# The inner rows of eight experts as one list of eleven chunks of 128

**Trace summary.** One profiled execution on the slowest core, in us unless ns is written; L12 is line 12 of the kernel. 1 busy time (PEld: TensorE's weight loads), 2 busy tenths in 40 slices (PEclk: granted clock), 3 DMA queues, 4 the chain that ended last, 5 costly groups with the idle time before them and its releaser, 6 DMA issues. The chain is left out here.

```text
span 1709.2 us, 24812 instructions
## 1 busy us (share of the span) xinstructions
PE 1373.5 (80%) x8103; PEld 1014.9 (59%) x8103; DVE 861.2 (50%) x2064; ACT 677.5 (40%) x1655; POOL 214.8 (13%) x598
## 2 busy tenths in 40 slices
PE   6576779997886775666669999997289999999967
PEld 3354456775353762444448865554257878888756
DVE  5577745555667565799955421111333332332234
ACT  4577723332612324567633322211133333333323
POOL 0000000000035200000001200000213434333110
PEclk9889979997979787689888999999589999999988
DMA  8211102100000001211116401111500000000000
GB/s 282 87 55 54 37 27 88 61 27 1 0 1 0 1 0 49 84 45 47 47 66 265 186 16 31 31 35 34 194 1 1 1 1 1 0 0 1 1 1 25
DMA packets 36704, 80.55 MB, mean 47 GB/s; under 512 B 4617, under 2 KB 17673, under 8 KB 35089
## 3 DMA queue, kind: packets, MB, share of 16 engines
q1 hardware_dynamic: 35088, 75.33, 12.6%
q0 software_dynamic: 1536, 4.20, 0.7%
HBM read 64.02 MB, written 15.50 MB: 47 GB/s over the span
## 5 line engine op out<-in xcount | busy, mean ns | idle before, releaser
L357 PE MATMUL bank<-ident,layer_attention_work 128*128 128x128 f32 x640 | 143.9, 330 | 88.1 <-DVE layer_attention_work L476 81.9
L357 PEld LDWEIGHTS bank<-ident,layer_attention_work 128*128 128x128 f32 x640 | 80.2, 160 | 151.1 <-ACT layer_attention_work L420 72.8
L430 ACT ACTIVATE layer_attention_work<-bank 128x128 f16<-128x128 f32 (+3 forms) x256 | 111.8, 437 | 90.9 <-PE bank L367 89.8
L470 DVE TENSOR_REDUCE layer_attention_work<-bank 128x1 f32<-128x128 f32 (+3 forms) x256 | 125.2, 489 | 43.0 <-PE bank L350 37.6
L420 ACT ACTIVATE layer_attention_work<-bank,layer_attention_work 128x128 f32<-128x128 f32 (+3 forms) x256 | 134.2, 524 | 21.9 <-DVE layer_attention_work L470 21.4
L2483 PEld LDWEIGHTS bank<-layer_attention_kv,layer_attention_probs 128*128 128x128 f32 x1024 | 133.2, 191 | 16.1 <-issue 5.2
L2532 ACT ACTIVATE layer_attention_probs<-bank 128x512 f32<-128x512 f32 x128 | 76.4, 597 | 159.0 <-PE bank L2472 156.4
L2483 PE MATMUL bank<-layer_attention_kv,layer_attention_probs 128*128 128x129 f32 x1024 | 135.6, 276 | 1.9 <-DVE layer_attention_o_tok L2589 1.6
L2472 PE MATMUL bank<-layer_attention_qT,layer_attention_kT 128*128 128x512 f32 x384 | 129.7, 446 | 1.4 <-DVE layer_attention_kT L2575 1.4
L476 DVE TENSOR_TENSOR layer_attention_work<-bank,layer_attention_work 128x128 f16<-128x128 f32 (+3 forms) x256 | 123.6, 483 | 5.5 <-ACT layer_attention_work L430 3.7
L347 PE MATMUL bank<-layer_attention_big 128*128 128x128 bf16 (+3 forms) x256 | 85.0, 333 | 38.2 <-DMA layer_attention_big<-qk_parts 37.9
(11 more groups left out here) (358 smaller groups left out, 2639.6 us busy)
## 6 DMA issues: line engine op xcount, KB each, us to landing
layer_experts_experts<-in_l_routed SPq DMA_DIRECT2D x8, 1920.0 KB, 10.9
layer_attention_big<-qk_parts SPq DMA_DIRECT2D x128, 96.0 KB
qk_parts<-layer_attention_big SPq DMA_DIRECT2D x8, 768.0 KB, 7.6
layer_attention_big<-qk_parts SPq DMA_DIRECT2D x64, 64.0 KB
layer_experts_combine_b<-combine_weights SPq DMA_DIRECT2D x8, 512.0 KB, 4.3
layer_experts_ring<-in_l_shared SPq DMA_DIRECT2D x10, 384.0 KB, 4.2
sorted_rows<-zerob SPq DMA_DIRECT2D x1, 2944.0 KB, 13.8
layer_experts_rows<-sorted_rows SPq DMA_DIRECT2D x23, 128.0 KB, 2.2
```

Source lines behind the costliest of these rows:

```text
L357: last = pe.transpose(T_BANKS[k % 2][:, m * P:(m + 1) * P], probs[:, k % 2, m * P:(m + 1) * P], c.ident)
L430: act.activation(hi[:, k % 2, 0:n], T_BANKS[k % 2][:, 0:n], ACT.Copy)\
L470: dve.tensor_reduce(negmax[:, at], S, AX.X, ALU.max, negate=True)\
```

**Timings so far.**

| what | before |
|---|---|
| median of 3 runs | 1712.88 us (1712.6 to 1718.73) |
| the profiled execution | 1710.94 us, span 1709.2 us |
| TensorE matmul busy | 1373.5 us, 80% of the span |
| VectorE busy | 861.2 us, 50% |
| ScalarE busy | 677.5 us, 40% |
| granted TensorE clock, mean | 0.903 of full speed |
| first mixture, from its first instruction to its last | about 233 to 398 us |

**Task.**

```python
def _L0_ffn_ref(hidden_states, gate_w, gate_up_proj, down_proj):
    ...
    flat = hidden_states.reshape(-1, H)                 # 1024 x 256
    logits = flat @ gate_w.T                            # 8 experts
    probs = jax.nn.softmax(logits, axis=-1)
    routing_weights, selected_experts = jax.lax.top_k(probs, TOP_K)   # 2 of 8
    gu = jnp.einsum('th,eoh->teo', flat, gate_up_proj)  # o = 2 * 176
    gate, up = jnp.split(gu, 2, axis=-1)
    act = jax.nn.silu(gate) * up                        # 176 inner rows per expert
    expert_out = jnp.einsum('tei,ehi->teh', act, down_proj)
    cw = jnp.zeros((T, N_EXPERTS), dtype=flat.dtype)
    cw = cw.at[jnp.arange(T)[:, None], selected_experts].add(routing_weights)
    out = jnp.einsum('te,teh->th', cw, expert_out)
    return out.reshape(B, S, H)
```

**Change tried.** The function for the first mixture is written anew. The inner rows of all experts, 8 x 176 = 1408, stand behind each other and are cut into eleven chunks of exactly 128 rows; a chunk can hold rows of two experts. There are 22 units. The host lays the weights out by chunk, so that one DMA loads a chunk into one of four ring slots. The broadcast of the routing weights for a chunk is written by partition ranges, one DMA for each expert that owns rows in it, into one of three slots. All units are unrolled. Three gate/ups run before the routing weights are turned, a fourth behind that, and the down of a unit runs behind the gate/up of the unit four later; the third unit uses PSUM banks of Y, which are zeroed only later. The products with up have four buffers. Both parts of a chunk's weights are split in one unit.

```diff
-class Experts:
...
-def mixture(nc, c, name, ex, gate, gate_loaded, gu_dram, down_dram, combine_dram, routing):
...
-class SigmoidRouting:
...
-L0_EXPERTS = Experts(8, 8, 176, 4)
-L2_EXPERTS = Experts(8, 10, 640, 5)
-RING_WORDS = DC * 2 * L2_EXPERTS.inter + len(L2_EXPERTS.chunks) * D
-MIX_WORDS = 4608
+MIX_WORDS = 512
+
+
+L0E, L0INTER = 8, 176
+L0CHUNKS = L0E * L0INTER // P
+CHUNK_WORDS = 2 * DC * P + D
 
 
 def layer0_experts(nc, c):
-    mixture(nc, c, "l0f", L0_EXPERTS, c.l0_gate, c.l0_gate_loaded, c.dram["l0_gu"],
-            c.dram["l0_down"], c.combine_dram[0:8], SoftmaxRouting())
+
+    name, E = "l0f", L0E
+    c.xn = c.part_sb("xn", [P, NT, D])
+    f = Front(c, name)
+    routing = SoftmaxRouting()
+    names = """logits_done router_step exp_wanted exp_done combine_ready combine_turned combineT_ready
+        combine_stored x_high x_split weights_high weights_split gate_up_done silu_done act_times_up
+        hidden_ready hidden_high hidden_split down_done x_added""".split()
+    s = {k: c.sem(f"{name}_{k}") for k in names}
+    SLOT, COMBINE_SLOT = 4, 3
+    chunk_loaded = [c.sem(f"{name}_chunk_loaded{i}") for i in range(SLOT)]
+    combine_loaded = [c.sem(f"{name}_combine_loaded{i}") for i in range(COMBINE_SLOT)]
+    bank, gate = c.bank, c.l0_gate
+    as_f32 = lambda ap: ap.bitcast(F32)
+
+    w = Work(c.part_sb("router", [P, MIX_WORDS]), MIX_WORDS)
+    logits, probs, top, rest, combine = [w.take(NT, E) for _ in range(5)]
+    rowmax, rowsum = [w.take(1, NT)[:, 0, :] for _ in range(2)]
+    combineT = c.part_sb("combineT", [P, TOK])[0:E, :]
+    ring = c.part_sb("ring", [P, SLOT, CHUNK_WORDS])
+    weight_parts = c.part_sb("weight_parts", [P, 2, SLOT, CHUNK_WORDS], F32R)
+    combine_b = c.part_sb("combine_b", [P, COMBINE_SLOT, TOK])
+    x_parts = c.part_sb("x_parts", [P, 2, DC, TOK], F32R)
+    silu = c.part_sb("silu", [P, 2, 512])
+    PRODUCTS = 4
+    product = c.part_sb("product", [P, PRODUCTS, 512])
+    hidden = c.part_sb("hidden", [P, 2, 512])
+    hidden_parts = c.part_sb("hidden_parts", [P, 2, 2, 512], F32R)
+
+    GUW = 2 * DC * P
+    UNITS = 2 * L0CHUNKS
+    EARLY = 2
+    part = lambda ch, a: weight_parts[:, a, ch % SLOT, :]
+    gu_part = lambda ch, a: part(ch, a)[:, 0:GUW].rearrange("p (k m n) -> p k m n", k=DC, m=2)
+
+    Y = bank[4:8]
+    GU = lambda k: bank[4:6] if k == EARLY else bank[2 * (k % 2):2 * (k % 2) + 2]
+    TURNED = bank[6:8]
+
+
+    def owners(ch):
+        row = ch * P
+        while row < ch * P + P:
+            e = row // L0INTER
+            end = min((e + 1) * L0INTER, ch * P + P)
+            yield e, row - ch * P, end - ch * P
+            row = end
+
+    combine_dmas = lambda ch: sum(len(list(owners(n))) for n in range(ch % COMBINE_SLOT, ch + 1, COMBINE_SLOT))
+
+    with nc.Block() as block:
+
+        @block.sync
+        def _(sp):
+
+            def load_chunk(ch):
+                if ch >= SLOT:
+                    sp.wait_ge(s["weights_split"], 2 * (ch - SLOT) + 2)
+                sp.dma_start(ring[:, ch % SLOT, :], c.dram["l0_chunks"][ch])\
+                    .then_inc(chunk_loaded[ch % SLOT], 16)
+
+            def load_combine(ch):
+                if ch >= COMBINE_SLOT:
+                    sp.wait_ge(s["hidden_ready"], 2 * (ch - COMBINE_SLOT) + 2)
+                for e, first, end in owners(ch):
+                    sp.dma_start(combine_b[first:end, ch % COMBINE_SLOT, :],
+                                 c.combine_dram[e].unsqueeze(0).to_broadcast([end - first, TOK]))\
+                        .then_inc(combine_loaded[ch % COMBINE_SLOT], 16)
+
+            for ch in range(SLOT):
+                load_chunk(ch)
+            sp.wait_ge(s["combineT_ready"], 2)
+            sp.dma_start(c.combine_dram, combineT).then_inc(s["combine_stored"], 16)
+            sp.wait_ge(s["combine_stored"], 16)
+            for ch in range(COMBINE_SLOT):
+                load_combine(ch)
+            for ch in range(COMBINE_SLOT, L0CHUNKS):
+                load_combine(ch)
+                if ch >= SLOT:
+                    load_chunk(ch)
+
+        @block.tensor
+        def _(pe):
+            f.tensor(pe)
+            pe.wait_ge(c.l0_gate_loaded, 16)
+            for t in range(NT):
+                for k in range(DC):
+                    last = pe.matmul(bank[3][:, t * E:(t + 1) * E], c.xnT[:, k, t * P:(t + 1) * P],
+                                     gate[:, k, :], start=(k == 0), stop=(k == DC - 1))
+            last.then_inc(s["logits_done"], 1)
+
+            def gate_up(k):
+                ch, half = k // 2, k % 2
+                if half == 0:
+                    pe.wait_ge(s["weights_split"], 2 * ch + 1)
+                if k == 1:
+                    pe.wait_ge(s["exp_wanted"], 1)
+                if k > EARLY:
+                    pe.wait_ge(s["act_times_up"], k - 1)
+                for m in range(2):
+                    steps = [(kk, a, b) for kk in range(DC) for a, b in PASSES]
+                    for j, (kk, a, b) in enumerate(steps):
+                        last = pe.matmul(GU(k)[m][:, :], gu_part(ch, a)[:, kk, m, :],
+                                         x_parts[:, b, kk, half * 512:(half + 1) * 512],
+                                         start=(j == 0), stop=(j == len(steps) - 1))
+                last.then_inc(s["gate_up_done"], 1)
+
+            def down(k):
+                ch, half = k // 2, k % 2
+                pe.wait_ge(s["weights_split"], 2 * ch + 2)
+                pe.wait_ge(s["hidden_split"], k + 1)
+                for q in range(4):
+                    t = 4 * half + q
+                    for a, b in PASSES:
+                        last = pe.matmul(Y[t // 2][:, (t % 2) * D:(t % 2 + 1) * D],
+                                         hidden_parts[:, a, k % 2, q * P:(q + 1) * P],
+                                         part(ch, b)[:, GUW:CHUNK_WORDS], start=False, stop=False,
+                                         skip_group_check=True)
+                last.then_inc(s["down_done"], 1)
+
+            pe.wait_ge(s["x_split"], NT // 2)
+            for k in range(EARLY + 1):
+                gate_up(k)
+            pe.wait_ge(s["combine_ready"], 1)
+            for t in range(NT):
+                last = pe.transpose(TURNED[t // 4][0:E, (t % 4) * P:(t % 4 + 1) * P], combine[:, t, :], c.ident)
+            last.then_inc(s["combine_turned"], 1)
+            gate_up(EARLY + 1)
+            pe.wait_ge(s["act_times_up"], EARLY + 1)
+            pe.wait_ge(s["combineT_ready"], 2)
+            for q in range(4):
+                pe.matmul(Y[q][:, :], c.zerob[:, 0:P], c.zerob[:, :], start=True, stop=False,
+                          skip_group_check=True)
+            for k in range(EARLY + 2, UNITS):
+                gate_up(k)
+                down(k - EARLY - 2)
+            for k in range(UNITS - EARLY - 2, UNITS):
+                down(k)
+
+        @block.scalar
+        def _(act):
+            f.scalar(act)
+            for g in range(NT // 2):
+                cols = slice(g * 256, (g + 1) * 256)
+                act.wait_ge(f.xnT_ready, g + 1)
+                act.activation(x_parts[:, 0, :, cols], c.xnT[:, :, cols], ACT.Copy).then_inc(s["x_high"], 1)
+
+            def high_weights(ch):
+                act.wait_ge(chunk_loaded[ch % SLOT], 16 * (ch // SLOT) + 16)
+                if ch >= SLOT:
+                    act.wait_ge(s["down_done"], 2 * (ch - SLOT) + 2)
+                act.activation(part(ch, 0)[:, 0:GUW], ring[:, ch % SLOT, 0:GUW], ACT.Copy)\
+                    .then_inc(s["weights_high"], 1)
+                act.activation(part(ch, 0)[:, GUW:CHUNK_WORDS], ring[:, ch % SLOT, GUW:CHUNK_WORDS], ACT.Copy)\
+                    .then_inc(s["weights_high"], 1)
+
+            def silu_of(k):
+                act.wait_ge(s["gate_up_done"], k + 1)
+                if k >= 2:
+                    act.wait_ge(s["act_times_up"], k - 1)
+                act.activation(silu[:, k % 2, :], GU(k)[0][:, :], ACT.Silu).then_inc(s["silu_done"], 1)
+
+            def high_hidden(k):
+                act.wait_ge(s["hidden_ready"], k + 1)
+                if k >= 2:
+                    act.wait_ge(s["down_done"], k - 1)
+                act.activation(hidden_parts[:, 0, k % 2, :], hidden[:, k % 2, :], ACT.Copy)\
+                    .then_inc(s["hidden_high"], 1)
+
+            high_weights(0)
+            high_weights(1)
+            routing.scalar(act, s["exp_wanted"], s["exp_done"], probs)
+            for k in range(EARLY + 1):
+                silu_of(k)
+            act.wait_ge(s["combine_turned"], 1)
+            for h in range(2):
+                act.activation(combineT[:, h * 512:(h + 1) * 512], TURNED[h][0:E, :], ACT.Copy)\
+                    .then_inc(s["combineT_ready"], 1)
+            high_weights(2)
+            high_weights(3)
+            for k in range(EARLY + 1, UNITS):
+                silu_of(k)
+                high_hidden(k - EARLY - 1)
+                ch, half = divmod(k - EARLY - 4, 2)
```

(241 more changed lines are left out.)

**Effect.** New time over old: 1.0055, so slower.

| what | before | after |
|---|---|---|
| median of 20 runs each, side by side | 1714.29 us (1708.73 to 1720.76) | 1724.35 us (1715.97 to 1732.55) |
| ratio | | 1.0055, 95% interval 1.004 to 1.0071 |
| the profiled execution | 1710.94 us, span 1709.2 us | 1724.16 us, span 1722.4 us |
| TensorE matmul busy | 1373.5 us | 1340.5 us |
| first mixture, start of its layer norm to that of the next part | 165.4 us | 178.2 us |

The change made the kernel slower by half a per cent. Its matmuls took less time, and still the mixture grew by 12.8 us of the 13.2 us by which the spans differ.

A forecast was written before the change was run, and what follows sets the result against it. TensorE was taken to set the pace between 254 and 394 us. Fewer units end the mixture 46 us earlier, less 5 us for held-up downs and dearer weights: minus 41 us, so 1671 us, range 1664 to 1680.

The forecast's parts named there:

- the term for what holds up the downs: First mixture: splitting both weight parts in one unit may hold up seven downs by 0.6 us; 5 us with dearer weights.
- fewer units take less time: First mixture on TensorE: units fall from 32 to 22, taking 81 us from the first down, the end 46 us earlier.
- The price of a unit: TensorE in the first mixture: one gate/up and one down take about 4.3 us, a single down some 1.6 us.
- routing comes later: Start of the mixture: transposes behind three gate/ups instead of one, combineT about 4.5 us later, first down near 266.7 us.
- The part from the routing weights to the first multiplication: Start of the mixture: the first multiplication by the weights comes 6.0 us after combineT, including a 3.43 us broadcast wait.
- the time would end on the other side: Mixture: Silu, products and splits hold each unit at 6.3 us instead of 4.3; 22 units take 138 us, kernel about 1717.

**Why the prediction was wrong.**

The main cause of the outcome: in the changed kernel each of the last seven weight loads stands in the sync engine's program behind the broadcast of the same chunk's routing weights, and that broadcast waits until the chunk three back has been multiplied. The loads are issued when ScalarE already stands at their split. With only these two statements swapped, by which each load goes out one chunk earlier, behind the broadcast of the chunk before, the kernel took 1673.3 us instead of 1724.35 (0.9752 of the kernel before instead of 1.0055); with three of the seven loads left late, 1695.04 us; with a fourth broadcast slot, so that the broadcast and the load behind it go out one chunk earlier, 1672.93 us.

Point by point:

- The forecast was 1671 us, from 1664 to 1680; measured were 1724.35 us. The step that failed is the term for what holds up the downs. It said that seven downs may be held up by 0.6 us each, 5 us with dearer weights, by the chain of splits. It took for granted that the weights would be there. The number of seven was right; what held them was the landing of the weights. At one such down TensorE stood still 5.66 us instead of the 0.77 us of the kernel with the loads ahead, and restarted at a granted clock of 0.50, so that the 12 matmuls of the down took 2.90 us and the 12 of the next gate/up 3.73 us instead of some 1.6 and 2.9. From the first down to the last end, the changed kernel took 47.6 us more than the one with the loads ahead (138.6 against 91.0 us), 6.8 us for each of seven late loads.
- The wait could have been seen ahead: the load of chunk 4 is issued after the multiplication of chunk 1, whose units 2 and 3 are multiplied beside gate/ups 5 and 6 because three units run ahead; its split stands beside unit 6. The diff alone says that issue and use fall into the same unit, and the kernel before shows that a broadcast takes 4.3 us in the median to land. The forecast had no term for a load that goes out late.
- A late load stops more than its own chunk. The Silu of a gate/up that began at 281.85 us and took 2.91 us, and so ended at 284.76 us, started only at 288.81 us: it stands behind the split in ScalarE's program. The Trainium skill's page "PSUM — Partial Sum Buffer", section "Engine vs sequencer instructions", says that the queues of ScalarE, VectorE and GpSimd are strictly first in, first out. The trace agrees with it in that 4.05 us.
- That fewer units take less time was right. Without late loads, 91.0 us pass from the first down to the last end against 132.2 before, 41.2 us less; 86 us were forecast, 81 for the units and 5 for held-up downs and dearer weights, or 46 us less. Two units without a held-up down would take 8.4 us (2 x 4.18, the distance of two downs in steady work); they take 9.37, so the split of both weight parts in one unit costs 1.0 us in each of seven pairs, not 0.6. The price of a unit was set a little low: by the rows it was taken from, 132.2 us less three single downs of 1.6 us over 29 units is 4.4 us and not 4.3, which makes the 81 us some 1.6 us longer. Full chunks cost next to nothing more in the matmuls: 403 ns for one of a gate/up and 291 ns for one of a down with the loads ahead, against 407 and 395, and 283 and 287 ns before.
- That routing comes later was right and a little small: the first down stood 29.0 us behind the start of the mixture in the kernel before, 35.4 us in the changed one, 35.7 and 33.6 us in the two repaired ones (loads ahead, and four broadcast slots). Forecast were 4.4 us more, measured 4.6 to 6.7. Some 2 us between these go with the clock: in the changed kernel and the one with the loads ahead the 32 matmuls of the router took 7.0 us, in the kernel before and the one with four slots 4.8 us, and from 241 to 246 us the granted clock was 0.50 in the changed kernel and 0.78 in the kernel before. Why it was lower in some of the traces and not in others is not shown. The part from the routing weights to the first multiplication was met: 5.9 us against 6.0.
- The forecast also said when the time would end on the other side: if the chain of Silu, products and splits with four units in flight held each unit at 6.3 us, by which the 22 units take 138 us and the kernel 1717 us. Measured were 138.6 us. The size was met by luck, the mechanism was not: four units in flight do not hold the chain back, since with the loads in time a unit takes 4.7 us. (With the first down near 266.7 us, which the forecast itself had worked out, 138 us lead to some 1723 us and not 1717.)

So the mixture as a whole went from 165.4 to 178.2 us: 6.4 us for the later first down, and 6.4 us since 41.2 us of gain met 47.6 us of late loads. In the profiles the two repaired kernels take 130.8 and 128.8 us for it, 34.5 and 36.6 us less than before. Their medians are 43.8 and 44.2 us lower. Most of the difference is the choice of the execution: the profiled execution of the kernel before took 1710.94 us, 6.2 us less than the 1717.11 us from which the medians are reckoned, and between the profiled executions the gain is 38.7 us for either kernel. The stretch behind the mixture, in which nothing was changed, took 1305 to 1311 us in the five traces; why it and the kernel before vary by some us is not shown.

**What to carry to other kernels.**

A load that the same engine issues behind another transfer inherits the wait of that transfer, so for each load follow the program of the engine that issues it and ask which event lets it go, and how long before the use that event lies. If it falls into the same unit as the use, the whole landing time lies open, once for each load, and TensorE pays again by the low clock behind the gap. When units are taken out and the pipeline is made deeper, the prefetch distance has to be counted again in units: here one slot more, or two statements swapped, was worth about 50 us (1724.35 to 1672.93 or 1673.3 us).

**What the runs showed of the hardware.**

The price of a gap is more than the gap. In the changed kernel a standstill of 5.66 us was followed by a down at a granted clock of 0.50, and a gate/up in a stretch granted 0.73, before the clock was back at 1.00. Of the 7.0 us by which the two units behind it were longer (16.36 instead of 9.37), 5.0 us were the longer gap at their end (5.76 instead of 0.77) and 2.0 us the slower matmuls. Over all seven late loads it is 4.7 us of gap and 2.1 us of slower matmuls, the gate/ups taking between 3.03 and 4.39 us instead of 2.91. The gaps of 0.77 us left the clock at 1.00 in the kernel with the loads ahead, as the row of two such units shows (busy time of TensorE, its weight loads, VectorE, ScalarE and GpSimd, then the granted clock):

```profile
285.10:294.40 9.30, 8.58 (x48) 7.26 (x48) 4.84 (x9) 3.29 (x6) 0.00 (x0) 1.00 0.28 93
```

The Trainium skill's page "TensorE: Matmul & The Clock Gate", section "HAM oscillation — how this bites in real kernels", describes the same: a wait for a transfer in each tile sends the clock down again each time. The rows agree, with some 2.1 us of slower matmuls for a gap here.
